# Picked rows in every second group of the max passes, wider query windows, and one table split moved to GpSimd

### What is the reference?

```python
# attention (twice; a third time with an edge bias and a feed-forward part)
q, k, v = ...                                  # x @ W, 8 heads of 16
alpha = jnp.sum(q[dst] * k[src], axis=-1) * SCALE
m = jax.ops.segment_max(alpha, dst, num_segments=N)
a = jnp.exp(alpha - m[dst])
a = a / jax.ops.segment_sum(a, dst, num_segments=N)[dst]
out = jax.ops.segment_sum(v[src] * a[:, :, None], dst, num_segments=N)
...
# maximum (twice)
def _gin_layer(h, src, dst, W, b):
    msgs = h[src]
    agg = jax.ops.segment_max(msgs, dst, num_segments=N_NODES)
    agg = jnp.where(jnp.isfinite(agg), agg, jnp.zeros_like(agg))
    return (h + agg) @ W + b
```

### What was edited?

Three parts. The picks of a maximum pass alternate: even groups pick three columns, odd groups two, so an odd group gathers 12 columns, and its matmuls are 128x256. A query window serves seven groups instead of four and is gathered straight from the query table, eight rows from the partition's destination on; the second copy of that table is gone, with the masked copies that aligned a window to it, and the first window is gathered ahead of the first rows. The table split before pass 5 runs on POOL, after its gathers of pass 4's node rows and ahead of pass 5's gathers, and PE waits for it there.

```diff
-PICKS = {5: 3, 6: 3}
+PICKS = {5: (3, 2), 6: (3, 2)}
...
-SHARE = 4
-CHUNK = 4
-QROWS = 2 * CHUNK
-CHUNKS = 784
+SHARE = 7
+QROWS = SHARE + 1
 SPANS = GROUPS // SHARE
-MOVES = SHARE + 1
+MOVES = SHARE - 1
...
         def picks(k, g):
-            return PICKS[k] if k in PICKS and g >= PICK_FROM else 0
+            return PICKS[k][g % 2] if k in PICKS and g >= PICK_FROM else 0
...
             def whole_rows(k, g):
-                v.tensor_copy(picked_rows, picked_ps[g % 2]).then_inc(s_whole, 1)
+                n = picks(k, g)
+                v.tensor_copy(picked_rows[:, 0:n, :], picked_ps[g % 2][:, 0:n, :]).then_inc(s_whole, 1)
...
             def one_hots(k, g):
-                for u in made(k):
+                for u in range(picks(k, g)):
...
             def move_on(k, g):
...
                 if g % SHARE == 0:
-                    moved(2, SHARE + 2, chunk_on[:, 0, span:span + 1], at - 1)
-                    moved(1, SHARE + 1, chunk_on[:, 1, span:span + 1], at)
-                else:
-                    moved(1, SHARE + 1 - g % SHARE, next_on[:, g:g + 1], at)
+                    return
+                rows3, left, n = window[:, g // SHARE % 2, :, :], QROWS - g % SHARE, window_moved(k, g)
+                if n > 1:
+                    v.wait_ge(s_moved, n - 1)
+                v.copy_predicated(rows3[:, 0:left, :], next_on[:, g:g + 1].unsqueeze(2).to_broadcast([P, left, D]),
+                                  rows3[:, 1:1 + left, :]).then_inc(s_moved, 1)
...
-            for stage, b in in_stages("graph", 1):
+            for stage, b in in_stages("graph"):
...
-                elif stage == 10:
-                    take_block_apart(5, b)
...
             def pick(k, g, it=None):
+                n = picks(k, g)
...
-                        ins = pe.matmul(picked_ps[g % 2], parts3[:, a, t, :], hots_made[g % 2][:, :, t, :],
+                        ins = pe.matmul(picked_ps[g % 2][:, 0:n, :], parts3[:, a, t, :], hots_made[g % 2][:, 0:n, t, :],
...
-                for u in range(MAKE):
-                    ins = pe.transpose(upright_ps[g % 2][:, MAKE - 1 - u, :],
+                n = picks(k, g)
+                for u in range(n):
+                    ins = pe.transpose(upright_ps[g % 2][:, n - 1 - u, :],
...
             def pick_rows(k):
-                pe.wait_ge(s_vec, MARK[f"parts{k}"])
+                if k == 5:
+                    pe.wait_ge(s_apart, 5 * NBLK)
+                else:
+                    pe.wait_ge(s_vec, MARK[f"parts{k}"])
...
             def store_kvq(k, name):
-                pairs = bass.AP(qtable[k].tensor, 0, [[CHUNK * D, CHUNKS], [1, QROWS * D]])
-                sp.dma_start(qchunks[k], pairs).then_inc(s_chunks, 16)
...
             def fetch_window(k, span):
-                fetch(window[:, span % 2, :, :].rearrange("p r f -> p (r f)"), qchunks[k],
-                      chunk_i[:, span:span + 1], s_window[span % 2])
+                fetch(window[:, span % 2, :, :].rearrange("p r f -> p (r f)"), qtable[k],
+                      dst_i[:, span * SHARE * GROUP:span * SHARE * GROUP + 1], s_window[span % 2])
...
                 with pool.Else():
+                    fetch_window(k, 0)
                     for g in range(GROUPS):
...
-                        if g == 0:
-                            pool.wait_ge(s_chunks, 16 * (att_number(k) + 1))
-                            fetch_window(k, 0)
+
+            def take_block_apart(b):
+                b0, b1 = BLOCKS[b]
+                pool.wait_ge(s_norm, 3 * NBLK + b + 1)
+                rows3 = H[:, b0:b1, :]
+                rest = work[:, REST_AT:REST_AT + (b1 - b0) * D].rearrange("p (i f) -> p i f", f=D)
+                if b:
+                    pool.wait_ge(s_apart, 5 * b)
+                pool.tensor_copy(parts3[:, 0, b0:b1, :], rows3).then_inc(s_apart, 1)
+                pool.wait_ge(s_apart, 5 * b + 1)
+                pool.tensor_tensor(rest, rows3, parts3[:, 0, b0:b1, :], ALU.subtract).then_inc(s_apart, 1)
+                pool.wait_ge(s_apart, 5 * b + 2)
+                pool.tensor_copy(parts3[:, 1, b0:b1, :], rest).then_inc(s_apart, 1)
+                pool.wait_ge(s_apart, 5 * b + 3)
+                pool.tensor_tensor(rest, rest, parts3[:, 1, b0:b1, :], ALU.subtract).then_inc(s_apart, 1)
+                pool.wait_ge(s_apart, 5 * b + 4)
+                pool.tensor_copy(parts3[:, 2, b0:b1, :], rest).then_inc(s_apart, 1)
...
             for k in range(2, PASSES):
                 run_pass(k)
                 fetch_nodes(k)
+                if k == 4:
+                    for b in range(NBLK):
+                        take_block_apart(b)
```

More of the change, by code:

```diff
@@ L205, in gnn_kernel @@
         qtable = {k: dram(f"qtable{k}", [NODES, D]) for k in range(PASSES) if KINDS[k] == ATT}
-        qchunks = {k: dram(f"qchunks{k}", [CHUNKS, QROWS * D]) for k in qtable}
         rows = {MAX: dram("rows_plain", [EPAD, D]), ATT: dram("rows_att", [EPAD, AW])}
@@ L264, in gnn_kernel @@
         next_on = sb("next_on", [P, GROUPS], U8)
-        chunk_on = sb("chunk_on", [P, 2, SPANS], U8)
-        chunk_i = sb("chunk_i", [P, SPANS], I32)
-        chunk_bit = sb("chunk_bit", [P, 2, SPANS], I32)
         unsorted_i = sb("unsorted_i", [P, 1], I32)
@@ L478, in gnn_kernel @@
         s_window = [sem(f"windows_landed{s}") for s in range(2)]
-        s_begun = sem("first_window_seen")
         s_moved = sem("windows_moved_on")
-        s_chunks = sem("query_chunks_stored")
         s_query = sem("edge_queries_landed")
@@ L531, in gnn_kernel @@
         s_pick = sem("rows_picked")
+        s_apart = sem("table_parts_laid")
         s_whole = sem("picked_rows_laid")
@@ L548, in picks @@
         def picks(k, g):
-            return PICKS[k] if k in PICKS and g >= PICK_FROM else 0
-        def made(k):
-            return list(range(picks(k, GROUPS - 1)))
+            return PICKS[k][g % 2] if k in PICKS and g >= PICK_FROM else 0
         def at(k, b):
@@ L579, in made_group @@
         def made_group(k, g):
-            return (GROUPS - PICK_FROM) * sum(bool(made(j)) for j in range(k)) + g - PICK_FROM
+            return (GROUPS - PICK_FROM) * sum(j in PICKS for j in range(k)) + g - PICK_FROM
         def source_loads(k, g):
-            return 16 * ((GROUPS - PICK_FROM) // 2 * sum(bool(made(j)) for j in range(k)) + (g - PICK_FROM) // 2 + 1)
+            return 16 * ((GROUPS - PICK_FROM) // 2 * sum(j in PICKS for j in range(k)) + (g - PICK_FROM) // 2 + 1)
         land_count = {}
@@ L598, in window_moved @@
         def window_moved(k, g):
-            return att_number(k) * (MOVES * SPANS) + g // SHARE * MOVES + 2 + g % SHARE
+            return att_number(k) * (MOVES * SPANS) + g // SHARE * MOVES + g % SHARE
         def stored(k, g):
@@ L884, in _ @@
             step(v.tensor_scalar(next_on[:, 1:GROUPS], moved, 0.0, None, ALU.is_gt))
[L885 to L889, removed]
             step(v.tensor_scalar(small[:, 5:6], small[:, 5:6], 1.0, None, ALU.is_gt), "far")
@@ L1027, in take_block_apart @@
                 b0, b1 = BLOCKS[b]
-                if k in (0, 5):
-                    v.wait_ge(s_norm, (3 * NBLK if k else 0) + b + 1)
+                if k == 0:
+                    v.wait_ge(s_norm, b + 1)
                 elif k == 1:
@@ L1112, in move_on @@
             def move_on(k, g):
[L1114 to L1121, removed]
-                if g % SHARE == 0:
-                    moved(2, SHARE + 2, chunk_on[:, 0, span:span + 1], at - 1)
-                    moved(1, SHARE + 1, chunk_on[:, 1, span:span + 1], at)
-                else:
-                    moved(1, SHARE + 1 - g % SHARE, next_on[:, g:g + 1], at)
+                if g % SHARE == 0:
+                    return
[4 more added lines that the diff above has]
+                                  rows3[:, 1:1 + left, :]).then_inc(s_moved, 1)
             def flat(a):
@@ L1249, in run_pass @@
                 else:
-                    v.wait_ge(s_begun, att_number(k) + 1)
-                    move_on(k, 0)
                     part_a(k, 0)
@@ L1603, in lay_fences, with last_max @@
                          flags[:, bass.ds(g, 1), :].to_broadcast([P, HEADS, GROUP + 1]))
[L1605 to L1609, removed]
+            def last_max(s, b):
+                act.copy(UA[:, b, 1, :, 0], MS[:, (s - 1) % RING, :, GROUP])
             def lay_queries(k, s, b, g):
@@ L1615, in lay_queries @@
                     act.wait_ge(s_window[first_of % 2], window_landed(k, first_of))
-                last_max(s, b, g)
+                last_max(s, b)
                 lay_fences(b, g)
                 rows3 = window[:, g // SHARE % 2, :, :]
-                act.wait_ge(s_moved, window_moved(k, g))
+                if g % SHARE:
+                    act.wait_ge(s_moved, window_moved(k, g))
                 act.copy(next_q, rows3[:, 1, :])
@@ L1696, in run_pass @@
                             act.wait_ge(s_upright, made_group(k, g) + 1)
```

(6 more changed lines are left out.)

### What did one profiled run look like?

How to read it: one execution, slowest core, us unless ns; L and a number is a source line. 1 busy time by engine, 2 the same in 40 slices (tenths; PEclk the granted TensorE clock), 3 DMA queues, 4 the chain that set the end, 5 groups by cost and what they waited for, 6 DMA issues and landing times.

```text
span 6598.9 us, 44667 instructions
## 1 busy us (share of the span) xinstructions
PE 2297.7 (35%) x14635; PEld 1382.9 (21%) x14635; DVE 4556.8 (69%) x5458; ACT 2520.9 (38%) x3136; POOL 3901.2 (59%) x3861
## 2 busy tenths in 40 slices
PE   3997500000020000000100000036787773888876
PEld 2775300000000000000000000023444441444443
DVE  7978687777767777776687777774555663665654
ACT  2340144443423443443344443433444442444443
POOL 1001377777747777775577777626665555566654
PEclk7998755555555555555555555557888885988887
DMA  1233454444435544443454444413333332333332
GB/s 63 82 121 136 136 161 159 148 149 155 149 120 165 161 149 157 149 148 120 152 168 149 148 150 154 139 45 92 104 102 101 101 98 79 101 108 104 102 100 90
DMA packets 262139, 826.79 MB, mean 125 GB/s; under 512 B 72363, under 2 KB 109275, under 8 KB 258116
## 3 DMA queue, kind: packets, MB, share of 16 engines
q0 software_dynamic: 165280, 426.11, 22.5%
q1 hardware_dynamic: 96679, 398.78, 16.7%
HBM read 492.30 MB, written 341.93 MB: 126 GB/s over the span
## 4 chain that ended last, share of the span: by engine, by line
POOL 37%; PE 28%; issue 22%; DVE 7%; ACT 2%; DMA 1%; another core or an unknown queue 1%; SPq 0%; DVEq 0%; POOLq 0%; ACTq 0%
POOL arena L2327 37%; PE pair_ps L1874 21%; PE pair_ps L1971 4%; DVE outs L925 1%; PE banks_ps L1949 1%; PE banks_ps L1840 1%; ACT outs L1712 1%; PE pair_ps L1883 0%; DVE work L1153 0%; DVE bn_st L703 0%; DVE outs L1003 0%; PE pair_ps L1987 0%; DVE H L1056 0%; DVE bias L1056 0%
## 5 line engine op out<-in xcount | busy, mean ns | idle before, releaser
L2327 POOL DMA_INDIRECT arena<-table,src_i x3596 | 3650.8, 1015 | 1772.1 <-issue 1256.9
L1852 PE MATMUL pair_ps<-ident,tails 128*128 128x128 f32 x9 | 2.7, 440 | 3365.8 <-DVE tails L1258 3365.8
L1874 PE MATMUL pair_ps<-bias,arena 128*128 128x384 bf16 x4050 | 799.6, 346 | 335.0 <-issue 295.5
L1098 DVE TENSOR_TENSOR pair_ps<-pair_ps,arena 128x1792 f32<-128x1792 f32 x168 | 341.5, 2033 | 709.1 <-DMA arena<-table,src_i 497.3
L1874 PE MATMUL pair_ps<-work,arena 128*128 128x384 bf16 x4050 | 758.3, 339 | 159.1 <-issue 158.1
L1003 DVE TENSOR_TENSOR_SCAN outs<-arena,banks_ps 128x1920 f32<-128x1920 f32 x112 | 465.2, 4153 | 492.7 <-ACT banks_ps L1698 452.0
L1852 PEld LDWEIGHTS pair_ps<-ident,tails 128*128 128x128 f32 x9 | 1.5, 213 | 3368.1 <-DVE tails L1258 3368.1
L1153 DVE TENSOR_TENSOR_SCAN work<-work,banks_ps 128x1920 f32<-128x1920 f32 x168 | 697.7, 4153 | 5.8
L1578 ACT ACTIVATE LD<-DE 128x112 f32<-128x112 f32 x168 | 49.8, 296 | 1422.0 <-issue 631.6
L1874 PEld LDWEIGHTS pair_ps<-bias,arena 128*128 128x128 bf16 x4050 | 405.3, 102 | 713.9 <-issue 503.9
L1598 ACT COPY outs<-work 128x1792 f32<-128x1792 f32 x171 | 541.8, 3170 | 0.0
(11 more groups left out here) (320 smaller groups left out, 4384.2 us busy)
## 6 DMA issues: line engine op xcount, KB each, us to landing
rows_att<-outs SPq DMA_DIRECT2D x165, 1008.0 KB
rows_plain<-outs SPq DMA_DIRECT2D x110, 896.0 KB
arena<-table,src_i POOLq DMA_INDIRECT x3596
kept_counts<-arena SPq DMA_DIRECT2D x15, 2000.0 KB, 6.4
bias<-sources SPq DMA_DIRECT2D x108, 192.0 KB
arena<-kept_counts SPq DMA_DIRECT2D x10, 2000.0 KB, 8.3
outs<-kept_counts SPq DMA_DIRECT2D x5, 2000.0 KB, 7.9
qchunks<-qtable SPq DMA_DIRECT2D x3, 3136.0 KB
```

The costliest lines, as they stand in the source:

```text
L1098: chain(v.tensor_tensor(prod, prod, ring[:, s, :, 0:D], ALU.mult))
L1874: ins = pe.matmul(picked_ps[g % 2], parts3[:, a, t, :], hots_made[g % 2][:, :, t, :], start=t == a == 0, stop=t == NB - 1 and a == 2)
L2327: pool.indirect_dma_start(dst, None, tab, bass.IndirectOffsetOnAxis(ap=idx, axis=0))\
```

### How long did it take before?

| what | us |
|---|---|
| median of 3 runs (6576.43 to 6598.5) | 6592.84 |
| the profiled execution's own time | 6600.51 |
| its span in the profile | 6598.9 |
| DVE busy | 4556.8 (69%) |
| POOL busy | 3901.2 (59%) |
| ACT busy | 2520.9 (38%) |
| PE busy | 2297.7 (35%) |

### What was expected?

The prediction took PE to set the maximum passes' period, with floors of PE (14.5 us) and POOL (14.4 us) meeting, and POOL to fill the attention passes: 6593 - 125 - 22 = about 6446 us, between 6360 and 6565.

### Did it help?

New time over old: 1.0115, so slower.

The changed kernel takes 6663.53 us (median of 7 runs, 6654.89 to 6674.83) beside 6587.95 us for the kernel before (8 runs, 6576.43 to 6598.5). The ratio is 1.0115, with a 95% interval of 1.0102 to 1.0127: slower by about 76 us, where 2% faster was forecast.

What follows compares the result with a forecast made beforehand.

Steps and rivals of the forecast that it cites:

- PE sets the period, by its matmuls: Maximum passes: PE's 75 matmuls (12.5 us) set the 16.6 us group; narrower ones return 1.1 to 1.2 us per group, 125 us.
- sparse issue on PE: Maximum passes: about 3.5 us per group, unexplained by the profile; may hang on the instruction count, which stays.
- POOL has slack, so a twelfth gather fits in: Maximum passes: POOL waits 3.1 us for a ring slot and does not set the period; 12 gathers fit in odd groups.
- POOL's floor: Maximum passes: gathers at 1.25 us each, 13.75 and 15.0 us per group, mean 14.4, meeting PE's 14.5.
- the other side: Maximum passes: POOL's wait follows the copies, PE's issue sets the loop; 68 us added, 22 saved, 6640 us; slower: 0.09.
- The attention passes: POOL issues almost without a gap there; six window gathers of 1.25 us fewer in each of three passes save 22 us.
- The table split on POOL: Before pass 5: may delay its first gather, about 3 us lost; 4 us of DVE work freed off the path.

### Why was the prediction wrong?

**The main cause.** In a maximum pass a group lasts as long as POOL's burst of gathers and a pause of about 3 us behind it, nearly whatever columns PE's matmuls have. From one single burst to the next it took 15.3 us at the median with 10 gathers, 16.6 to 16.9 us with 11 and 17.8 to 18.2 us with 12, over the kernel before, the changed one and six variants of them. So a twelfth gather in every odd group made the groups longer and the narrower matmuls gave next to nothing back: the mean group went from 17.71 to 18.62 us, and by the medians of the two kernels (16.6 us before; 16.8 and 17.9 us after) about 0.7 us of this 0.9 us are the longer bursts.

The rest goes with bursts that run into one another, 39 of 56 bursts in the changed kernel beside 16 of 79 before. PE runs at full pace for the first 12 us or so of a burst (kernel before; the changed one has longer starts too) and then hardly gets on until 2 to 3 us after the last gather, so in a pair run together its rows come late: such a pair lasted 37.7 us on average in the changed kernel, where 16.8 and 17.9 us would make 34.7. With a pause of 2.81 us without gathers put after every burst of the changed kernel, none ran together, and the ratio to the kernel before went from 1.0115 to 0.985. The kernel before, which has such pairs too, was not run with a pause.

**"PE sets the period, by its matmuls" was the step that failed.** It was read off a row in which DVE, ACT and POOL wait and PE seems busy. But about 3.5 us per group of sparse issue on PE were put down as unexplained and left in place, and these were the point: in the kernel before they began about 12 us into a burst of gathers and ended when POOL paused (77 of 90 stretches, at the median 2.03 us after the last gather). With the narrower matmuls alone, and 11 gathers as before, the kernel got slower by 0.29%, where the prediction wanted 1.1 to 1.2 us less in each of 108 groups. With one gather fewer in each picked group, and PE's work untouched, it got faster by 2.6%.

**"POOL has slack, so a twelfth gather fits in" fell with it.** The prediction put POOL's floor at its gathers alone, 13.75 and 15.0 us, and POOL's wait of 3.1 us before each burst looked like room. It is the time that PE needs to recover and ACT to copy, and it begins only when the gathers stop. One more gather in odd groups alone cost 0.66%, 43 us; about as much time in copies within SBUF (1.38 us), at the end of the same bursts, cost nothing (ratio 0.9987). The prediction named this as the other side, with 68 us for 54 gathers and 6640 us, and gave the slower outcome a chance of 0.09; the measured 6663.53 us lies 24 us beyond even that. Merging of bursts was not in it, and fits the sign of these 24 us, which were not isolated.

**What the parts add up to.** The twelfth gather alone cost 0.66%, the narrower matmuls alone 0.29%, the other two parts (the query windows and the table split) gained 0.12% (an interval that just reaches no change): 0.83% together, of the 1.15% measured. The rest appears only with gather and narrow matmuls together. Neither was seen to make bursts merge by itself (1 and 14 merged, beside 16 before); together they did (39). These counts are of one profiled execution each, and the kernel before was profiled only where it took 6588 us, not beside the single changes, where it took 6555 us. That PE then delivers within a burst is seen in the changed kernel's trace, as a copy of the turned rows 2 to 3 us before the first burst was over; why just this pair of lengths does it was not isolated, and neither was why narrow matmuls alone cost 0.29%.

**The lower clock and long gathers do not explain it.** The granted clock fell from 0.85 to 0.91 of full speed to 0.78 to 0.81 in the maximum passes. It fell to 0.80 to 0.85 with the narrower matmuls alone too, at 0.3% of time, and with the pause after every burst it was 0.84 and 0.88 in two windows of 200 us while the kernel was 1.5% faster than before. Some gathers of the changed kernel lasted 4.3 us in place of 0.95 us, but the run-together bursts of 23 that held one took 36.7 us on average, and those without 38.6 us.

**The attention passes were sized about right.** Six window gathers fewer in each of three passes were put at 22 us; pass 5's first gather came 28.6 us earlier. The table split on POOL was put at some 3 us lost: the first gather came 5.7 us after the last store of the table was issued, in place of 1.8 us, so it lost about 3.9 us by an estimate from these two. With the wider windows and the split alone, though, the kernel gained only 7 us, so most of it did not reach the end.

**What stays open** is by which path the gathers slow PE. PE's instructions come 0.7 us apart, or a multiple of it, in such stretches. The records of instruction loading show nothing that would do it; the DMA view of the kernel before, from 4600 to 5430 us, has (queue, packets, MB, share of 16 engines):

```profile
q1 hardware_dynamic: 13156, 51.43, 17.8%
q0 software_dynamic: 16256, 33.32, 15.5%
q14 instruction: 15, 0.12, 0.0%
```

The Trainium skill, "Runtime: NRT & Kernel Launch", section "Instruction fetch mechanics", says that an engine's instruction memory is refilled in blocks of 16 KiB, and that a taken branch to a target outside the two blocks at hand stalls until that one is fetched. The packets of 16 KiB (queue 8) are absent from this stretch, in which PE's loop branches back some 23 times (830 us, two groups of 17.7 to 17.9 us each time), so the trace does not bear out that this is what happens here.

### What carries over to other kernels?

When every engine of a loop waits and one shows short pieces of work with "issue" gaps between them, the gaps are the finding: look at what the other engines do when they begin and when they end, before a term is called fixed. A wait that starts when an engine falls silent is not its slack; before giving such an engine more to do, put a dummy of another kind in the wait and see whether it costs anything. And where two engines disturb each other, spacing the disturber out can be worth more than taking work away: here eight useless copies per group made the changed kernel faster by 0.985 / 1.0115, some 2.6%.

### What was not expected of the hardware?

- Indirect gathers on POOL slow PE's instruction issue, but only in the later part of a burst: in the kernel before, from about 12 us after its first gather to 2 us after its last, PE goes from a matmul each 0.17 us to an instruction each 0.7 us or a multiple of it; in the merged bursts of the kernel after this lasts mostly 15 to 19 us at a time.
- Some gathers last as long as a run of operations on DVE. In the kernel after, 22 gathers of 4.3 us stand in place of 0.95 us; each begins 0.6 us after the start of a run of ten one-hot operations on DVE and ends 0.8 us after its end. The order of time:

```profile
5810.49 4.10 DVE L1005 TENSOR_TENSOR work<-arena,KEEP 128x640 bf16<-128x640 bf16 x10
5811.10 4.32 POOL L2301 DMA_INDIRECT arena<-table,src_i  x1 [0.30 <-issue]
```

  In the kernel before, four gathers last 6.5 us, about a run of fifteen. This is not the rule: in the kernel before, 322 gathers of under 1.1 us lie wholly within such runs. The Trainium skill, "DMA: Bandwidth & Descriptors", section "SWDGE vs HWDGE vs iDMA", says that POOL writes the descriptors of such DMAs into SBUF and that DVE, in a mode that takes two ports, locks it out. The long gathers look like such a lock, but no run here shows which mode these one-hot operations run in, and the 322 short ones were not held up.
